# Attention block on eight cores: start of GpSimd's additions, one tile moved from TensorE to VectorE, and length of TensorE's warm-up

### What is the reference?

```python
# x: (16, 256, 32, 32), 8 heads of 32 channels, N = 1024 positions
xn = group_norm(x, scale, bias)                  # 8 groups of 32 channels
q, k, v = wq @ xn + bq, wk @ xn + bk, wv @ xn + bv
attn = softmax(q^T k / sqrt(32))                 # per head, 1024 x 1024
out = wo @ (v attn^T) + bo
return x + out
```

### What does the change do?

Three things change. GpSimd's first addition of section S waits until all of VectorE's additions of section S-1 are done; before, it waited for the first of them. The eighth tile of section 5 is added by VectorE and no longer summed by TensorE. The first warm-up has 21 products in place of 16, the one after the means 3 in place of 2, and the one on `ks` 9 rounds in place of 6.

```diff
-WARM_UPS = {None: 16, ("mean",): 2}
+WARM_UPS, WARM_ROUNDS = {None: 21, ("mean",): 3}, 9
...
-GPS_TILES, TENSOR_TILES = 2, (0, 1, 0, 0, 0, 1, 0, 2)
+GPS_TILES, TENSOR_TILES = 2, (0, 1, 0, 0, 0, 0, 0, 2)
 VEC_TILES = [tuple(range(GPS_TILES, MB - n)) for n in TENSOR_TILES]
 ADDED, GPS_ADDED = [sum(len(tiles) for tiles in VEC_TILES[:S]) for S in range(ALL_SECTIONS + 1)], 2
...
                             if S > 0 and h == 0:
-                                pool.wait_ge(added_v, ADDED[S - 1] + 1)
+                                pool.wait_ge(added_v, ADDED[S])
...
-                        nc.tensor.matmul(banks[j][:, :], rows[:, P * i:P * i + P], rows[:, 0:HALF], start=True, stop=True)
+                        nc.tensor.matmul(banks[j][:, :], rows[:, P * (i % MB):P * (i % MB) + P], rows[:, 0:HALF], start=True, stop=True)
...
-                    warm_up_rows(6)
+                    warm_up_rows(WARM_ROUNDS)
```

### What did one profiled run look like?

The page is one execution under the profiler, slowest core; times in us unless marked ns, Lnnn a source line. Parts: engine busy times, 40 slices in busy tenths (PEclk is TensorE's granted clock), DMA queues, the critical chain, the costliest instruction groups (busy, mean ns, idle before and its releaser), DMA issues.

```text
span 226.9 us, 3309 instructions; the slowest of 8 cores (224.0 to 226.9 us)
## 1 busy us (share of the span) xinstructions
PE 211.6 (93%) x1214; PEld 112.1 (49%) x1214; DVE 189.5 (84%) x220; ACT 163.4 (72%) x175; POOL 63.1 (28%) x31
## 2 busy tenths in 40 slices
PE   7799899999889999999999599999998999899991
PEld 7757785453355535553655135553653355344440
DVE  3485889999999969998999979987995599679661
ACT  2266389899948878998788739997777777777501
POOL 8517654100900082007100830026004400450000
PEclk9959999999999999999999969999999999999999
DMA  6934543232200030333000212341003000300112
GB/s 133 312 123 185 189 185 141 109 134 82 98 0 0 3 142 0 139 139 142 3 0 3 92 46 80 117 159 66 3 0 95 0 0 3 94 0 0 61 34 92
DMA packets 10260, 18.17 MB, mean 80 GB/s; under 512 B 1152, under 2 KB 2304, under 8 KB 10240
## 3 DMA queue, kind: packets, MB, share of 16 engines
q1 hardware_dynamic: 10096, 17.64, 22.6%
q10 hardware_dynamic: 144, 0.26, 0.4%
HBM read 3.22 MB, written 2.10 MB: 23 GB/s over the span
## 4 chain that ended last, share of the span: by engine, by line
PE 66%; DVE 18%; issue 7%; ACT 3%; DMA 3%; SPq 1%; POOL 0%; DVEq 0%; ACTq 0%; POOLq 0%
PE st L893 22%; PE po L908 20%; DVE acc_v L697 9%; PE pj L773 6%; PE pj L834 6%; DMA xs<-x 3%; PE pj L804 3%; PE st L834 2%; ACT probs L483 2%; DVE scaled L558 2%; PE pj L958 1%; PE po L804 1%; DVE gn L530 1%; DVE by_head L575 1%; PE pj L860 1%
## 5 line engine op out<-in xcount | busy, mean ns | idle before, releaser
L483 ACT ACTIVATE probs<-st,neg_bound 128x1024 f32<-128x1024 f32 x128 | 136.9, 1114 | 36.9 <-PE st L893 33.6
L697 DVE TENSOR_TENSOR acc_v<-acc_v,probs 128x2048 f32<-128x2048 f32 x36 | 84.3, 2342 | 1.0
L893 PE MATMUL st<-qs,ks 128*128 128x512 f32 x256 | 80.2, 426 | 3.7 <-ACT probs L483 2.9
L393 POOL TENSOR_TENSOR acc_g<-probs 128x1024 f32<-128x1024 f32 x16 | 44.1, 2780 | 123.7 <-ACT probs L483 106.9
L893 PEld LDWEIGHTS st<-qs,ks 128*128 128x128 f32 x256 | 42.8, 190 | 51.1 <-ACT probs L483 29.0
L908 PE MATMUL po<-probs,v 128*32 128x512 f32 x512 | 62.0, 600 | 0.0
L908 PEld LDWEIGHTS po<-probs,v 128*32 128x32 f32 x512 | 13.4, 109 | 31.3 <-issue 29.6
L697 DVE TENSOR_TENSOR acc_v<-acc_g,probs 128x2048 f32<-128x2048 f32 x8 | 18.3, 2284 | 0.0
L617 DVE STREAM_TRANSPOSE scratch<-pj 128x512 f32<-128x512 f32 x7 | 5.0, 711 | 10.2 <-PE pj L804 10.2
L669 DVE TENSOR_REDUCE norms<-pj 128x1 f32<-128x512 f32 x12 | 8.2, 685 | 3.3 <-PE pj L860 3.3
L412 ACT ACTIVATE part_h<-pj,vec 128x512 fp32r<-128x512 f32 x13 | 9.0, 690 | 2.0 <-PE pj L834 1.9
(11 more groups left out here) (141 smaller groups left out, 216.2 us busy)
## 6 DMA issues: line engine op xcount, KB each, us to landing
qs<-part_h SPq DMA_DIRECT2D x16, 256.0 KB, 2.5
ks<-part_h SPq DMA_DIRECT2D x12, 256.0 KB, 2.6
qs<-part_l SPq DMA_DIRECT2D x8, 256.0 KB, 2.4
ks<-part_l SPq DMA_DIRECT2D x6, 256.0 KB, 2.4
out<-xs SPq DMA_DIRECT2D x3, 512.0 KB, 4.3
xs<-x SPq DMA_DIRECT2D x4, 256.0 KB, 4.4
xs<-x SPq DMA_DIRECT2D x1, 1024.0 KB, 8.9
ks<-oh SPq DMA_DIRECT2D x4, 256.0 KB, 3.2
```

Source lines behind the costliest of these rows:

```text
L393: nc.gpsimd.tensor_tensor(acc_g[:, hs, :], probs[:, (T - 1) % RING, hs, :], probs[:, T % RING, hs, :], ALU.add).then_inc(added_g, 1)
L483: nc.scalar.activation(probs[:, T % RING, 2 * h:2 * h + 2, :], st[h][:, :, :], ACT.Exp, bias=neg_bound[:, g:g + 1], scale=SCALE).then_inc( ...
L697: nc.vector.tensor_tensor(acc_v[:, :, :], before[:, :, :], probs[:, T % RING, :, :], ALU.add).then_inc(added_v, 1)
L893: ins = nc.tensor.matmul(st[e][:, j, :], ks[0:K, g, 2 * e + j, P * m:P * m + P], qs[0:K, g, 2 * e + j, HALF * h:HALF * h + HALF], start=Tr ...
```

### What were the times without the change?

| | us |
|---|---|
| time, median of 3 runs | 228.01 (227.44 to 238.38) |
| the profiled execution, device time | 228.66 |
| its span, slowest core (core 7) | 226.9 |
| its spans, all cores | 224.0 to 226.9 |

### What did the forecast say?

TensorE was taken as the limit, waiting for VectorE before section 3's sums and itself limiting section 5. The terms -2.1 - 0.3 - 0.8 + 0.8 = -2.4 us gave 225.6 us, range 223.4 to 227.9.

### Faster or slower?

Faster: a run takes 1.4% less time than it did.

| | before | after |
|---|---|---|
| time, median, us | 228.01 | 224.74 (224.04 to 224.84, 4 runs) |
| ratio of the times | 1 | 0.9862, 95% interval 0.9823 to 0.9902 |
| span, slowest core, us | 226.9 | 222.9 |
| spans, all cores, us | 224.0 to 226.9 | 220.3 to 222.9 |
| granted TensorE clock, by core | 0.976 to 0.992 | 0.991 to 1.000 |

The kernel is 1.4% faster, less than the 2% that would count as faster here. The ratio above goes by means, 227.7 us before and 224.6 us after, so the gain is 3.1 us.

What follows compares the result with a forecast made beforehand.

Steps and rivals of the forecast that it cites:

- the stall: Where section 4 begins: VectorE's last addition takes 2.3 us with the new wait, so 2.1 us leave TensorE's path.
- the clock: Behind TensorE's wait at section 4's begin: a shorter wait may give up to 1 us back; 0.3 us counted.
- the moved tile: Section 5: TensorE, the limit there, is spared 0.8 us of products; VectorE was idle, so its added 2.3 us fit.
- the prologue: Ten more warm-up products add 1.7 us, only 0.89 us was idle: the means and all behind start 0.8 us later.
- In the other sections: Outside section 4: GpSimd's pair started while or after VectorE's last addition ran and was itself stretched; effect counted as nothing.
- this gain of about 1 us: First projections: cores that ran them at half clock may win about 1 us back; not counted for the slowest core.

### Why was the prediction right in its direction and wrong in its steps?

I predicted 225.6 us within 223.4 to 227.9 us; the kernel takes 224.74 us. The sum was -2.4 us. The measured change is -3.3 us by the medians of the table and -3.1 us by the means behind the ratio. That the sum came so near is luck. On core 7 the parts were: 2.5 us gained at the stall, where I had counted 2.1; 1.3 us there by the clock, where I had counted 0.3; 0.1 us by the moved tile, where I had counted 0.8; 1.7 us gained in the prologue, where I had counted a loss of 0.8; and about 0.4 us lost in section 1 and 0.3 us in section 7, where I had counted nothing. Together with 0.1 us at the end that is 5.0 us on core 7, and it comes to 3.1 us in the time only because core 7 had been the slowest before, in an execution of 228.66 us, and another core was the slowest after.

**The main cause.** The kernel gains because a product of 8 elements per partition on VectorE (`by_head`), in section 3 of the eight that a core works through, no longer waits for the second half of GpSimd's pair of additions. Before, it took 2.16 us instead of 0.17 us on every core. VectorE had no slack in that section, so its last addition began just behind the start of GpSimd's next pair and took 4.38 us instead of 2.3 us, and TensorE waited 2.44 us for it and then ran at a granted clock of 0.50 for a while. With nothing changed but a wait of GpSimd's second half of that one section until this product is done, the kernel took 224.2 and 224.8 us, where the unchanged kernel took 229.1 and 229.3 us on that chip; with the new wait in that section alone it took 224.82 us, as fast as with the whole change (224.74 us).

**The step that failed: "In the other sections the pair started while or after the last addition ran, and was itself stretched (...), so nothing moves."** That is, I put the effect of the new wait outside section 4 at nothing, and it had its main effect in section 3. I looked only at the additions, and for them it is true. In section 3 the addition kept the pair back until its own end in the kernel before too, so I took the pair's real start to be the same. But with the new wait it begins 0.15 us behind the addition's end, and its second half about 0.3 us later than before against the same addition: 0.07 us behind the small product instead of about 0.25 us ahead of it. The profile showed a 2.16 us instance of `by_head` before the change; a mean over its four instances hides it.

**The stall of section 4.** I said that the last addition of section 3 took 4.38 us because GpSimd's pair had started 0.16 us ahead of it, and that 2.1 us leave the path. Exclusion between the two engines is what the runs show, and the size was nearly right: TensorE's wait of 2.44 us went. But the addition was late only because VectorE had lost 2.0 us shortly before. With the new wait in section 4 alone, TensorE kept 0.33 us of waiting and the kernel took 225.2 and 225.6 us; with it in section 3 alone, the old wait of section 4 did no harm. On the exclusion the Trainium skill ("SBUF — State Buffer", "Who interferes with whom") says that a VectorE operation with both inputs in SBUF and a GpSimd operation that reads SBUF exclude each other for a whole instruction, and that the order of issue decides who waits. The traces agree: `by_head` (two SBUF inputs) ended with GpSimd's pair at 108.9 us, while the reduction of `norms` out of PSUM ran its usual 0.69 us beside that pair. The same section says that a cast can contend with GpSimd as well, when its operands meet the conditions of the modes that use both pairs of ports. The 1.23 us instead of 0.43 us for the cast of `xh`, while GpSimd's pair ran, agrees.

**The clock behind the stall.** I counted 0.3 us and the traces show 1.3 us: from the sums of section 3 to those of section 4 core 7 took 24.07 us before and 22.77 us after. The granted clock fell to about 0.50 (1.2 GHz) on all eight cores behind the 2.44 us of idle time. It did not fall on any core where the wait in section 4 alone had left 0.32 to 0.38 us. It does not always fall behind the longer one: with the longer warm-up alone, three cores of eight had the 2.44 us and stayed at 1.00.

**The moved tile.** I counted 0.8 us for the eight products that TensorE is spared, because VectorE was idle there. Measured, it is 0.1 us on the path: TensorE came to the sums sooner than VectorE could end its additional 2.3 us, waited 0.7 us, and later lost 0.2 to 0.3 us more to the cast under GpSimd's pair. The whole change without the moved tile took 224.03 us, though not timed side by side with it. I had compared VectorE's idle time with the length of the addition, but not when that addition could end. VectorE was late there because `by_head` was held up for 2.2 us in section 5 too; that this alone made the 0.7 us is worked out from the trace and was not tried.

**The prologue.** I charged 0.8 us, because ten more products at 0.17 us each would delay the means. They did not. In the kernel after, the first warm-up of 42 products took 7.06 us on core 7, against 6.78 us for 32 before, and the means started at 8.5 to 9.5 us on all cores, against 8.7 to 9.5 us. On core 7 before, 6 to 7 products began in each microsecond up to 8 us; after, it was 10 and 11 from 6 us on. So ten more products did not cost ten times 0.17 us there. The clock then stayed up: between 10 and 20 us the granted clock had fallen to about 0.50 on five cores of the kernel before, core 7 among them, and read 1.00 on all eight after. The start of the first scores was 25.5 to 26.5 us on all cores, against 25.7 to 28.0 us. The longer warm-up alone took 227.61 us, a ratio of 0.9969, so it is worth about 0.7 us when alone. I had named this gain of about 1 us and not counted it.

**Costs I did not see.** In section 1 the new wait delays GpSimd's pair and with it VectorE's scaling of the next image: TensorE waits 1.00 to 1.06 us for `by_head` there instead of 0.75 to 0.79 us, and the section takes 0.2 to 0.4 us more. On one core of eight of the kernel after, in the profiled execution, the clock fell behind that wait and the section took 1.5 us more; the same happened on one core with the new wait in all sections alone and on one with the whole change but the moved tile, and on none in the profiled executions where section 1 had its old wait. In the kernel after, that core was the slowest (222.9 us; the others 220.3 to 222.1 us). Also the end of the span came 8.4 to 8.8 us behind the start of the last output products on six of the eight cores, where it had been 7.6 to 7.7 us on six of eight before; the instructions up to the issue of the last store take the same time in both, and why what follows took 1 us more is open. It did not decide the time in these two executions: the slowest core had 8.77 us of it before and 7.77 us after.

### What carries over to other kernels?

Where two engines exclude each other by instruction, look for the shortest operations with an outsized duration, one instance at a time: a 0.17 us operation that waits 2 us costs as much as a stretched large one, and a mean over a line hides it. Then follow the loss to the place where it is paid, which can be 20 us and a section later, and take away its first link; here one wait on one half of one pair brought the whole gain of this part of the kernel (186.7 us from the first scores to the last output products, against 190.3 before and 187.2 with the whole change). Idle time on an engine is room for more work only if the work can end before somebody waits for it. And look for the same conflict again behind the change: the product that was freed in section 3 was still held up in section 5.

### What did the runs show of the hardware that was not expected?

- A start shifted by 0.3 us decided 2 us, and on all eight cores alike: the `by_head` of section 3 took 2.15 to 2.18 us on every core of the kernel before and 0.17 us on every core of the kernel after.
- What the clock does behind the same idle time depends on the core and the run. Behind the 2.44 us stall, with the longer warm-up alone, core 1 read 0.50 to 0.71 from 128 to 136 us and cores 0, 5 and 7 stayed at 1.00; their spans were 225.9, 222.9, 223.0 and 223.0 us. What decides it is not shown.
- In the first microseconds the granted clock reads 1.00 although TensorE begins fewer of its 128-column products in a microsecond than a little later. Stretches of the first warm-up on core 7 after (us, length, busy us, instructions, granted clock, DMA share, GB/s):

```profile
5.00:6.00 1.00, 1.00 (x7) 1.00 0.51 94
6.00:7.00 1.00, 1.00 (x10) 1.00 0.90 302
7.00:8.00 1.00, 1.00 (x11) 1.00 0.99 341
```

  Seven products begin in one microsecond and eleven two microseconds later. The Trainium skill ("TensorE: Matmul & The Clock Gate", "What's actually happening") calls half rate the default state, which activity ends. The rise of the counts goes that way, by 1.6 times and not by two, while the column of the granted clock shows no change.
